# Twelve shared tiles behind the sorted pairs, and two selective scans as one pipeline of 16 rows

### Which function is being tuned?

```python
# second: 2 shared experts and 16 routed ones, two of them per token
out = einsum(silu(gs) * us, wd_s)                  # the shared part, every token
weights, indices = top_k(softmax(flat @ router_w), 2)
out = out + einsum(silu(g) * u * comb, wd_r)       # the routed part

# third: a selective scan forward and one backward in time
def _mamba(x, in_w, conv_w, ...):
    xi, z = split(x @ in_w.T)
    u = silu(causal_conv(xi) + conv_b)
    dt, Bm, Cm = split(u @ xproj_w.T)
    delta = softplus(dt @ dt_w.T + dt_b)
    # for every position: h = exp(delta * A) * h + delta * B * u ;  y = h . C
    return (y + u * Dp) * silu(z) @ out_w.T
out_fw = _mamba(x, fw weights) + x
out_bw = flip(_mamba(flip(x), bw weights) + flip(x))
out = layernorm(concatenate([out_fw, out_bw]) @ proj_w.T + proj_b)
```

### What does the change do?

In the second layer, units 0 to 19 are now shared tiles, 20 to 67 the sorted pairs, and 68 to 79 the last 12 shared tiles. Rows 0 to 3 are combined from units 52, 56, 60 and 64 on, row 4 from unit 76, rows 5 to 7 behind the loop.

In the third layer, one function runs 16 passes: 0 to 7 forward, 8 to 15 backward. The small weights, `xproj_w` and `proj` are held for both sides; `in_w`, `dt_w` and `out_w` have one buffer each, which is loaded a second time within the pipeline: `in_w` and `dt_w` at the end of pass 6, `out_w` in pass 8. The barrier and the initial work between the two directions no longer exist.

```diff
-    AT_COMBINE, PIECES, SPACING = 64, 3, 4
+    AT_COMBINE, PIECES = (52, 56, 60, 64, 76), 3
+    FRONT = TILES + TPB
...
         def tile_of(n):
-            return n if n < NT else None
+            t = n if n < FRONT else n - ALL
+            return t if n < FRONT or n >= FRONT + ALL else None
 
         def pair_of(n):
-            return n - NT if n >= NT else None
+            return n - FRONT if FRONT <= n < FRONT + ALL else None
...
-                    if g == 0:
-                        dve.wait_ge(y_copied, unit_of(PAIRS * h))
+                    t = TPB * u + TPB - 1
+                    dve.wait_ge(y_copied, 1 + (t if t < FRONT else t + ALL))
...
-                u, piece = (n - AT_COMBINE) // SPACING, (n - AT_COMBINE) % SPACING
-                if 0 <= u < ROWS and piece < PIECES:
-                    combine(u, piece)
-            for u in range(ROWS, BATCH):
+                for u, first in enumerate(AT_COMBINE):
+                    if first <= n < first + PIECES:
+                        combine(u, n - first)
+            for u in range(len(AT_COMBINE), BATCH):
...
-def mamba_direction(core, name, flipped, c_dram, part_dram, w, proj_dram, bias_dram=None):
+def both_scans(core, c_dram, part_dram, sides, proj_drams, bias_dram):
...
+        AT_OTHER = 2
+        def side(b):
+            return b // BATCH
...
+            def load_in(d):
+                wait_from(sp, z_ready, CI * BATCH * d)
+                sp.dma_start(in_w[:, :, :], sides[d]["in_w"].rearrange("(k p) n -> p k n", p=P)).then_inc(in_loaded, 16)
+                wait_from(sp, dt_ready, CI * BATCH * d)
+                sp.dma_start(dt_w[:, :], sides[d]["dt_w"]).then_inc(in_loaded, 16)
+
+            def load_out(d):
+                wait_from(sp, out_ready, KC * BATCH * d)
+                sp.dma_start(out_w[:, :, :], sides[d]["out_w"].rearrange("(k p) n -> p k n", p=P)).then_inc(out_loaded, 16)
+
+            load_in(0)
+            load_weights(0)
+            load_out(0)
...
+                    if s == STEPS - 1 and b == BATCH - 2:
+                        load_in(1)
+                    if s == 20 and b == BATCH:
+                        load_out(1)
...
-            for b in range(BATCH):
+            for b in range(PASSES):
                 row(b)
+                if b == 0:
+                    load_weights(1)
...
             def inner(b, p, c):
+                if b % BATCH == 0 and c == 0:
+                    pe.wait_ge(in_loaded, IN_LOADS * (side(b) + 1))
...
             def project_out(b, at, last):
                 if at == 0:
+                    pe.wait_ge(out_loaded, 16 * (side(b) + 1))
...
+                if b == AT_OTHER:
+                    negative_exp(1)              # ScalarE, after pass 2
...
+                if b == AT_OTHER:
+                    spread_skip(1)               # GpSimd, after pass 2
...
-    mamba_direction(core, "fw", False, c_rows[0], part, fw, proj_w[0:DIM, :], proj_b)
-    mamba_direction(core, "bw", True, c_rows[1], part, bw, proj_w[DIM:2 * DIM, :])
+    both_scans(core, c_rows, part, (fw, bw), (proj_w[0:DIM, :], proj_w[DIM:2 * DIM, :]), proj_b)
```

More of the change, by code:

```diff
@@ L920, in sorted_moe_layer @@
         ys = sb("ys", [P, RING, PAIR, DIM])
-        OWN = TILES + TPB
+        OWN = FRONT
         ysh = sb("ysh", [P, OWN, DIM])
@@ L959, in tile_of @@
         def tile_of(n):
-            return n if n < NT else None
+            t = n if n < FRONT else n - ALL
+            return t if n < FRONT or n >= FRONT + ALL else None
         def pair_of(n):
-            return n - NT if n >= NT else None
+            return n - FRONT if FRONT <= n < FRONT + ALL else None
         def unit_of(r):
-            return NT + r
+            return FRONT + r
         def logits_in(h):
@@ L1387, in row_stats @@
     dve.sem_inc(ready, 1)
-def mamba_direction(core, name, flipped, c_dram, part_dram, w, proj_dram, bias_dram=None):
-    adds = bias_dram is None
+def both_scans(core, c_dram, part_dram, sides, proj_drams, bias_dram):
     nc = core.nc
+    name = "scans"
+    w = sides[0]
+    DIRS = len(sides)
+    PASSES = DIRS * BATCH
     CI = w["Alog"].shape[0] // P
@@ L1417, in mamba_direction @@
         sem = Signals(nc, ctx, name)
[L1418 to L1421, removed]
+        in_w, xproj_w, dt_w = sb("in_w", [P, KC, 2 * CI * P]), sb("xproj_w", [P, DIRS, CI, XD]), sb("dt_w", [R, CI * P])
+        out_w, proj = sb("out_w", [P, CI, DIM]), sb("proj", [P, DIRS, KC, DIM])
+        cw, vec = sb("cw", [P, DIRS, CI, K]), sb("vec", [P, DIRS, 3, CI])
+        A = sb("A", [P, DIRS, CI, N])
         pick = sb("pick", [P, N, P], BF16)
-        skip = sb("skip", [P, CI, P])
+        skip = sb("skip", [P, DIRS, CI, P])
         xn, xT = sb("xn", [P, TPB, DIM]), sb("xT", [P, 2, KC, SEQ])
@@ L1426, in mamba_direction @@
         xd = sb("xd", [XD, SEQ])
-        if not adds:
-            bias = sb("bias", [P, DIM])
+        bias = sb("bias", [P, DIM])
         parts = sb("parts", [P, 2, SEQ], BF16)
@@ L1440, in mamba_direction @@
         pw = ps("pw", [P, 2, SEQ])
-        loaded, late_loaded, consts = sem("loaded"), sem("late_loaded"), sem("consts")
+        consts = sem("consts")
+        loaded, late_loaded = [sem(f"loaded{d}") for d in range(DIRS)], [sem(f"late_loaded{d}") for d in range(DIRS)]
         names = ("pick_half conv_part xn_ready turned xT_ready x_ready xi_ready tap_ready conv_ready u_ready z_ready z_read sz_ready xd_ready xd_copied xd_read "
@@ L1444, in mamba_direction @@
                  "b_sent dA_ready g_ready scanned hc_ready summed y_ready "
[L1445 removed]
+                 "out_ready cat_ready proj_ready proj_read stored fetched bias_loaded in_loaded out_loaded stats_ready chain_dve chain_act").split()
         (pick_half, conv_part, xn_ready, turned, xT_ready, x_ready, xi_ready, tap_ready, conv_ready, u_ready, z_ready, z_read, sz_ready, xd_ready, xd_copied, xd_read,
@@ L1448, in mamba_direction, with time, passes_in_order @@
          b_sent, dA_ready, g_ready, scanned, hc_ready, summed, y_ready,
-         out_ready, cat_ready, proj_ready, proj_read, stored, fetched, stats_ready, chain_dve, chain_act) = (sem(n) for n in names)
+         out_ready, cat_ready, proj_ready, proj_read, stored, fetched, bias_loaded, in_loaded, out_loaded, stats_ready, chain_dve, chain_act) = (sem(n) for n in names)
         c_loaded = [sem(f"c_loaded{i}") for i in range(RING)]
         block = sem.block()
-        LOADS, LATE_LOADS = 16 * 6, 16 * (4 if adds else 5)
-        def time(ap):
-            return ap[:, ::-1] if flipped else ap
+        LOADS, LATE_LOADS, IN_LOADS = 16 * 5, 16 * 2, 16 * 2
+        AT_OTHER = 2
+        def side(b):
+            return b // BATCH
+        def time(b, ap):
+            return ap[:, ::-1] if side(b) else ap
+        def passes_in_order(row):
+            for b in range(PASSES):
+                row(b, b % 2, first=b == 0, last=b == PASSES - 1, more=b < PASSES - 2)
         def chunk_read_at(s):
@@ L1467, in _, with load_weights @@
         def _(sp):
[L1468 to L1477, removed]
+            def load_weights(d):
+                w = sides[d]
+                for dst, src in ((A, w["Alog"]), (cw, w["conv_w"])):
+                    sp.dma_start(dst[:, d, :, :], src.rearrange("(k p) n -> p k n", p=P)).then_inc(loaded[d], 16)
+                with nc.allow_non_contiguous_dma(reason="short vectors"):
+                    for i, n in enumerate(("conv_b", "dt_b", "Dp")):
+                        sp.dma_start(vec[:, d, i, :], w[n].rearrange("(k p) -> p k", p=P)).then_inc(loaded[d], 16)
+                for dst, src in ((xproj_w, w["xproj_w"]), (proj, proj_drams[d])):
+                    sp.dma_start(dst[:, d, :, :], src.rearrange("(k p) n -> p k n", p=P)).then_inc(late_loaded[d], 16)
+            def load_in(d):
[9 more added lines that the diff above has]
+            load_out(0)
+            sp.dma_start(bias[:, :], row_of(bias_dram).broadcast_to([P, DIM])).then_inc(bias_loaded, 16)
             def store_c(b):
@@ L1490, in row @@
                                  .broadcast_to([P, Q * SEQ])).then_inc(c_loaded[s % RING], 16)
-                    if s == 18 and b + 1 < BATCH:
+                    if s == 18 and b + 1 < PASSES:
                         store_c(b + 1)
-                    if s == 6 and adds and b > 0:
+                    if s == 6 and b > BATCH:
                         fetch(b - 1)
@@ L1496, in row, with part_of @@
                         store(b - 1)
+                    if s == STEPS - 1 and b == BATCH - 2:
+                        load_in(1)
+                    if s == 20 and b == BATCH:
+                        load_out(1)
             def fetch(b):
-                wait_from(sp, stored, 16 * b)
-                sp.dma_start(y[:, :, :], part_dram[:, TPB * b:TPB * (b + 1), :]).then_inc(fetched, 16)
+                sp.wait_ge(stored, 16 * b)
+                sp.dma_start(y[:, :, :], part_of(b)).then_inc(fetched, 16)
             def store(b):
```

(87 more changed lines are left out.)

2 lines of the change are left out of this document (1 added, 1 removed).

### What did one profiled run look like?

One profiled execution on the slowest core, in us unless ns is written; L12 is line 12 of the kernel. 1 busy time (PEld: TensorE's weight loads), 2 busy tenths in 40 slices (PEclk: granted clock), 3 DMA queues, 4 the chain that ended last, 5 costly groups with the idle time before them and its releaser, 6 DMA issues. The chain is left out here.

```text
span 6504.7 us, 68293 instructions
## 1 busy us (share of the span) xinstructions
PE 4417.0 (68%) x19724; PEld 2308.9 (35%) x19724; DVE 4622.2 (71%) x10426; ACT 2879.1 (44%) x5655; POOL 2882.5 (44%) x2088
## 2 busy tenths in 40 slices
PE   4300000898847988886888986399388887488884
PEld 2200000555523333332333332266143433244443
DVE  6699998554167999994999998522666765655556
ACT  3222221113426666654666663244144443177780
POOL 0289897002337878875888875111311110000000
PEclk7655555998868999998999999599688888699996
DMA  0200000002523444442444443323322220244430
GB/s 31 78 0 0 1 0 15 0 0 58 157 83 117 139 146 140 139 146 78 143 144 148 146 146 133 103 74 91 93 70 68 84 62 17 39 72 66 71 50 33
DMA packets 288203, 517.41 MB, mean 80 GB/s; under 512 B 36815, under 2 KB 197262, under 8 KB 287598
## 3 DMA queue, kind: packets, MB, share of 16 engines
q1 hardware_dynamic: 262510, 467.06, 24.5%
q0 software_dynamic: 12288, 33.57, 1.6%
q10 hardware_dynamic: 13056, 12.59, 0.6%
HBM read 428.82 MB, written 84.28 MB: 79 GB/s over the span
## 5 line engine op out<-in xcount | busy, mean ns | idle before, releaser
L1828 POOL TENSOR_TENSOR fw_G<-fw_G,fw_Cs 128x1024 f32<-128x1024 f32 x256 | 611.4, 2392 | 194.1 <-DVE fw_G L1897 192.7
L1828 POOL TENSOR_TENSOR bw_G<-bw_G,bw_Cs 128x1024 f32<-128x1024 f32 x256 | 611.2, 2391 | 194.2 <-DVE bw_G L1897 192.8
L1897 DVE TENSOR_TENSOR_SCAN bw_G<-bw_dA,bw_B 128x1024 f32<-128x1024 f32 x256 | 584.8, 2284 | 32.6 <-ACT bw_dA L1680 6.6
L1897 DVE TENSOR_TENSOR_SCAN fw_G<-fw_dA,fw_B 128x1024 f32<-128x1024 f32 x256 | 584.8, 2284 | 31.6 <-ACT fw_dA L1680 6.1
L1532 PE MATMUL bw_py<-bw_G,ident 128*128 128x512 f32 x1024 | 492.4, 604 | 6.7 <-POOL bw_G L1828 5.5
L1532 PE MATMUL fw_py<-fw_G,ident 128*128 128x512 f32 x1024 | 492.3, 604 | 6.1 <-POOL fw_G L1828 4.8
L3237 DVE CUSTOM_DVE_ANT_0 causal_prob<-causal_far,causal_pscore 128x384 f32<-128x384 f32 (+3 forms) x512 | 243.5, 486 | 283.5 <-PE causal_pscore L3000 281.6
L480 PE MATMUL scan_pk<-ident,qkv 64*128 64x64 f32 x384 | 51.9, 317 | 543.0 <-ACT scan_kqv L508 510.0
L525 ACT ACTIVATE scan_seen<-scan_states 128x1024 f32<-128x1024 f32 x128 | 131.1, 1024 | 617.5 <-DVE scan_states L637 470.7
L1680 ACT ACTIVATE bw_dA<-bw_delta,bw_A 128x511 f32<-128x511 f32 x512 | 334.9, 717 | 154.5 <-DVE bw_G L1897 154.0
L1680 ACT ACTIVATE fw_dA<-fw_delta,fw_A 128x511 f32<-128x511 f32 x512 | 334.9, 717 | 153.5 <-DVE fw_G L1897 152.9
(11 more groups left out here) (527 smaller groups left out, 11256.0 us busy)
## 6 DMA issues: line engine op xcount, KB each, us to landing
fw_Cs<-c_rows SPq DMA_DIRECT2D x256, 512.0 KB, 3.6
bw_Cs<-c_rows SPq DMA_DIRECT2D x256, 512.0 KB, 3.6
lsh_stack<-lsh_query_parts SPq DMA_DIRECT2D x256, 128.0 KB, 3.0
causal_stack<-qk_parts SPq DMA_DIRECT2D x256, 128.0 KB, 7.0
lsh_others<-lsh_angles SPq DMA_DIRECT2D x64, 256.0 KB, 4.0
sorted_x<-scan_blank SPq DMA_DIRECT2D x2, 6144.0 KB, 28.8
moe_xs<-sorted_x SPq DMA_DIRECT2D x48, 256.0 KB, 3.3
moe_sorted_y<-moe_ys ACTq DMA_DIRECT2D x48, 256.0 KB, 3.7
```

What stands on the lines that cost most here:

```text
L1828: pool.tensor_tensor(G[:, s % REUSE, :, :], G[:, s % REUSE, :, :], Cs[:, s % RING, :, :], ALU.mult).then_inc(hc_ready, 1)
L1897: dve.tensor_tensor_scan(flat(G[:, s % REUSE, :, :]), flat(dA[:, s % RING, :, :]), flat(B[:, s % 2, :, :]), 0.0, ALU.mult, ALU.add).then_i ...
```

### How long did it take before?

| | before |
|---|---|
| median of the runs | 6502.66 us |
| the profiled execution: its own time / its span | 6506.52 us / 6504.7 us |
| granted TensorE clock, mean of the span | 0.834 |
| VectorE busy | 4622.2 us (71%) |
| TensorE busy | 4417.0 us (68%) |
| GpSimd busy | 2882.5 us (44%) |
| ScalarE busy | 2879.1 us (44%) |
| scan instructions, 256 in each direction | 584.8 us each, 2284 ns of one |

### Did it help?

The edit saved 1.7% of the run time.

The changed kernel takes 6388.33 us, the median of 4 runs (6378.35 to 6397.93), against 6501.26 us (4 runs) for the kernel before. The ratio is 0.9826, with a 95% interval of 0.981 to 0.9841: 113 us, or 1.7%, faster.

A forecast was written before the change was run, and what follows sets the result against it. The prediction took two stretches to count, between the scan directions and at the second layer's end, where VectorE idles behind a drain. It summed 6503 - 85 - 35 = 6383 us, range 6366 to 6410 us.

The forecast's parts named there:

- the seam between the two directions: Third layer, last forward to first backward scan: pipelining both directions together gains 96 - 8 - 3 = 85 us.
- in-line work: VectorE work of the first backward row that stays between the scan steps: seven operations, some 8 us.
- wait for the weights: Third layer: second load of `in_w`, issued about 14 us ahead of its first use; 3 us of waiting allowed.
- the whole chain of projections: First backward row's projections, run one after the other within the 96 us gap between directions; no size of their own.
- The second layer: Twelve shared tiles moved behind the sorted pairs start the last gather about 40 us earlier; 35 us of it counted.
- row 5, combined behind the loop: Second layer: combining row 5 only behind the loop delays the last gather a little, part of counting 35 of 40 us.
- the pairs, which share their units with routing: Second layer: sorted pairs sharing units with routing, the other reason for counting 35 us of the 40.
- The way to a slower kernel: Pairs slow from 4.3 to about 5.8 us (72 us) and TensorE blocks the scan: about 6540 us; slower, chance 0.03.
- TensorE's queue: Third layer: in order, it blocks the scan until reloaded weights and next row's chain are through, giving back 85 us.

### Why was the prediction right?

The forecast was 6383 us, within 6366 to 6410; the measured median is 6388.33 us. Both of its terms were found in the stretches in which they were put; in both, a part of the working was off.

**The main cause is the seam between the two directions.** With the new scans alone, and the second layer as before, the kernel took 6407.72 us instead of 6492.08 us: 84 us of the 118 us that the whole change gave on the same chip. The prediction summed 85 us: a gap of 96 us between the last forward and the first backward scan, less 8 us of VectorE work that stays, less 3 us of waiting for reloaded weights. The traces give 90.4 us for that row and 91 to 93 us for the whole layer, by execution. Both deductions were too large. The in-line work cost 5.5 us: the last forward row takes 118.4 us from its first scan to its last, where it took 113.0 us without the next row's projections beside it. The wait for the weights was nil: the load landed 6.3 us after its issue, and its first use came 17.1 us after it.

**What in the seam cost the time** the prediction named as a list, with "the whole chain of projections" as its last item. When that chain alone was put back between the passes, with the loads still ahead and no barrier, the kernel took 6428.85 us instead of 6373.65: 55.2 us. In the trace this is 55.4 us of the 90.4; the other 35.0 us belong to the drain of the last forward row, the boundary between the calls and the loads. How those 35 us divide was read from the trace before (18, 7 and 8 us) and not tested one by one.

**The second layer** was summed at 35 us: 12 tiles of 40 us in all, moved behind the pairs, let the last gather start 40 us earlier, of which row 5, combined behind the loop, gives back some. The gather started 39.7 us earlier and the layer ended 34.5 us earlier in the first profile. With this part alone the kernel gained 28 us (6464.51 us against 6492.08), and the layer ended 28 us earlier in that trace, so 35 us is the upper end of what executions show. With only 4 tiles moved the gather started 7.7 us earlier and the layer ended 7.3 us earlier; VectorE waits for the gather's data there (9.56 us), as it did before the change (21.10 us), so there the end follows the gather's start. With 12 tiles VectorE no longer waits for it.

That the first profile came out at the 35 us is in part luck, since the 5 us of the 40 were lost elsewhere than the prediction had it. It named row 5, combined behind the loop, and the pairs, which share their units with routing. In the trace row 4, the first of the four rows that this gather fetches, costs the most: its data were there about 11.5 us after the gather's start (as in the three traces in which VectorE waits for it), but its place in the loop let it begin only at 15.9 us, 4.3 us later. The last gather was no limit: VectorE took up row 7 right behind row 6, without a wait for data. An earlier place for row 4 was not tested.

**The way to a slower kernel** did not come about. Pairs run against scatter and routing hardly slowed down: the last stood at 1797.62 us and the first at 1590.08 us, 207.5 us for 48, where it was 206.8 us before; other executions had up to 210.3 us, and 72 us more were feared. And TensorE's queue never waited for the second set of weights.

The pause of TensorE at the end of the second layer is also seen in its clock. In the kernel before, TensorE had no matmul between 1850 and 1900 us, and the granted clock in that stretch is 0.50, the lower of the two levels, 1.2 GHz; after the change, the 50 us from 1800 us on, in which the moved tiles run, hold 129 matmuls at 0.93. The pause became shorter and didn't go away: TensorE is idle for 45.8 us ahead of the third layer's first matmul, where it was 74.4 us. The Trainium skill, page "TensorE: Matmul & The Clock Gate", Part 1, says that "the default state is throttled, and activity releases the throttle". This case's trace agrees, by the 0.50 and the 0.93. No term of the sum rested on it.

The terms as the traces have them, 91 to 93 us and 27 to 35 us, make 118 to 128 us, and the medians gave 113 us in the first set of runs and 118 us in the second. What lies between is of the size by which layers without any change differ: one of them took 782 us in one execution of the changed kernel and 767 us in another, with a granted clock of 0.88 and 0.90. Why the clock differs was not tested.

### What carries over to other kernels?

Two calls of the same pipeline on different weights are one pipeline of twice the rows: look at the time from the last step of one call to the first step of the next, and expect back all of it but the in-line work. Most of it is likely to be the latency of the new fill, a chain over several engines none of which is busy, and not the loads or the barrier; loading weights early without interleaving the fill would have left 55 of 90 us here. A gather that stands alone at the end of a stage can be covered with independent work of the same stage moved behind its producer; the gain is how much earlier the gather starts, less what the consumer loses behind it. Here 39.7 us became 34.5, most of it since the first gathered row had a fixed place in the loop that came 4.3 us too late. Look also at when the producer's last output leaves: units put behind it in the same pipeline delay its store (8.8 to 10.6 us after the last product here, 6.7 before).

### What was not expected of the hardware?

In the pipeline, a VectorE operation that takes 2.29 us alone took up to 4.30 us while GpSimd ran a product. From the timelines of VectorE and of GpSimd after:

```profile
2788.91 4.30 DVE L1907 SCALAR_TENSOR_TENSOR scans_delta<-scans_du,scans_delta 128x2048 f32<-128x2048 f32 x1
```

```profile
2786.41 4.65 POOL L1873 TENSOR_TENSOR scans_G<-scans_G,scans_Cs 128x1024 f32<-128x1024 f32 x2
```

GpSimd's two products end at 2791.06 us, and VectorE's operation ends 2.15 us after that, as if it had only then begun; GpSimd's products took their usual 2.3 us each. This is so for 5 of the 16 times that the operation runs; the passes that hold them last 123.2 to 124.7 us from first scan to first scan, the others 122.0 to 122.4 us. Seven times it took 2.9 us and four times, the first of them alone, 2.28 or 2.29 us. In the kernel before it took 2.29 to 4.50 us. GpSimd waits too: where VectorE's operation took 2.28 us (from 2666.29 us on), the second of GpSimd's two products beside it took 4.42 us instead of 2.36, and the two together 6.73 us instead of 4.65.

```profile
2666.29 2.28 DVE L1907 SCALAR_TENSOR_TENSOR scans_delta<-scans_du,scans_delta 128x2048 f32<-128x2048 f32 x1
```

```profile
2664.05 6.73 POOL L1873 TENSOR_TENSOR scans_G<-scans_G,scans_Cs 128x1024 f32<-128x1024 f32 x2
```

The scans beside them, with one input in PSUM, kept their 2.29 us. The Trainium skill, page "GPSIMD Engine Reference", section 1 (Specifications), lists the SBUF interfaces as shared with VectorE, with contention for VectorE instructions that have two SBUF inputs. This operation has two, and the trace agrees, with 4.30 us against 2.29. So a `head` hidden between scan steps is not free on VectorE, but in the last forward pass, where its two operations took 2.96 and 2.90 us, it made the pass 5.5 us longer; run as a block of its own, the chain cost 55 us more than that.
